# A gated product turned by DMA transposes of its halves instead of by TensorE

## The diff under test

For the 114 jobs that start before the recurrence and its last tile have ended, the product is written to PSUM (`ps_t`, padded to 384 columns), its two f16 halves are made there, untransposed, in the same odd stage, and one DMA transpose of 128 x 768 f16 on SyncE's queue turns both at once into `ht`. The gate writes into one of two buffers that the halves later overwrite. On ScalarE gate and lead stand in the odd stage, the gate ahead of the velocity; on VectorE product and rest stand there too, the product ahead of the next state. TensorE's transposes are gone from these jobs; the 22 jobs of the tail keep them.

```diff
+        halves = [sb(f"halves{i}", [P, 2, len(HK) * P], F16) for i in range(2)]
+        gate_out = [half[:].rearrange("p a h -> p (a h)")[:, 0:2 * H].bitcast(F32) for half in halves]
...
+        padded = ps_t[:].rearrange("p k t -> p (k t)")
+        prod = padded[:, 0:H]
...
+            def halves_turned(pos, j):                                   # SyncE
+                n = pos.jobs(j)
+                sp.wait_ge(s["hts_rdy"], n + 1)
+                if n:
+                    sp.wait_ge(s["y_mm"], n)
+                sp.dma_start_transpose(ht[:].rearrange("p a k t -> p (a k) t"),
+                                       halves[n % 2][:].rearrange("p a h -> p (a h)")).then_inc(s["ht_in"], 16)
...
+                if pos.tile > XTILE:                                     # SyncE, tile_part
+                    halves_turned(pos, -1)
...
+                    if ffn and i in (2, 4):
+                        halves_turned(pos, i // 2 - 1)
+                    if experts and i == 6:
+                        halves_turned(pos, 2)
...
             def hidden_lead(pos, j):                                     # ScalarE
-                act.wait_ge(s["ht_mm"], pos.jobs(j) + 1)
+                n = pos.jobs(j)
+                act.wait_ge(s["h_rdy"], n + 1)
+                act.activation(halves[n % 2][:, 0], padded, ACT.Copy).then_inc(s["hth_rdy"], 1)
...
-                    if chain and i % STAGES:                             # ScalarE, tile_part
-                        velocity(pos, i)
-
-                    if before and i == 0:
-                        hidden_lead(pos, -1)
                     if ffn and i in (1, 3):
                         gate_of(pos, i // 2)
                     if experts and i in (5, 7):
                         gate_of(pos, i // 2)
-                    if ffn and i in (2, 4):
-                        hidden_lead(pos, i // 2 - 1)
-                    if experts and i == 6:
-                        hidden_lead(pos, 2)
+                    if chain and i % STAGES:
+                        velocity(pos, i)
+
+                    if ffn and i in (1, 3) or experts and i in (5, 7):
+                        hidden_lead(pos, i // 2)
...
             def hidden_rest(pos, j):                                     # VectorE
+                n = pos.jobs(j)
+                dve.wait_ge(s["hth_rdy"], n + 1)
+                tt(halves[n % 2][:, 1], padded, halves[n % 2][:, 0], ALU.subtract).then_inc(s["hts_rdy"], 1)
...
-                    if ffn and i == 3 or experts and i == 7:             # VectorE, ahead of next_state
+                    if ffn and i in (1, 3) or experts and i in (5, 7):
                         hidden(pos, i // 2)
...
-                    if ffn and i == 1 or experts and i == 5:             # VectorE, behind next_state
-                        hidden(pos, i // 2)
...
-                    if before and i == 0:
-                        hidden_rest(pos, -1)
-                    if ffn and i in (2, 4):
-                        hidden_rest(pos, i // 2 - 1)
-                    if experts and i == 6:
-                        hidden_rest(pos, 2)
+                    if ffn and i in (1, 3) or experts and i in (5, 7):
+                        hidden_rest(pos, i // 2)
...
             def up_of(pos, j, x, weights):                               # TensorE
+                if pos.jobs(j):
+                    pe.wait_ge(s["h_rdy"], pos.jobs(j))
...
             def down_of(pos, j, weights, first=True, final=True):
-                pe.wait_ge(s["hts_rdy"], pos.jobs(j) + 1)
+                n = pos.jobs(j)
+                if n < TURNED:
+                    pe.wait_ge(s["ht_in"], 16 * (n + 1))
+                else:
+                    pe.wait_ge(s["hts_rdy"], n + 1)
...
-                        turn_of(pos, 0)                                  # and turn_of of the jobs 1, 2, 3
```

More of the change, by code:

```diff
@@ L137 @@
 JOB_OF += [JOBS0[TILES + 1] + x for x in range(SLOTS - XFIRST)]
+TURNED = JOBS0[TILES + 1]
+assert TURNED % 2 == 0
 class Pos:
@@ L198, in build @@
         qp = sb("qp", [P, 2, NC, P], F16)
-        hid = sb("hid", [P, H])
+        halves = [sb(f"halves{i}", [P, 2, len(HK) * P], F16) for i in range(2)]
+        gate_out = [half[:].rearrange("p a h -> p (a h)")[:, 0:2 * H].bitcast(F32) for half in halves]
+        hid = gate_out[0]
         ht = sb("ht", [P, 2, len(HK), P], F16)
@@ L225, in build @@
         todo = sb("todo", [1, 2 * SLOTS], I32)
-        tok = [sb(f"tok{i}", [P, 1], I32) for i in range(TAGS)]
+        toks = sb("toks", [P, TAGS], I32)
+        tok = [toks[:, i:i + 1] for i in range(TAGS)]
         ws = [cols[:, 6 + i:7 + i] for i in range(TAGS)]
@@ L246, in build @@
                  "qsum psum1 psum3 psum3a psum4 qh_rdy qp_rdy "
-                 "up_mm sg_rdy h_rdy ht_mm hth_rdy hts_rdy y_mm lg_mm sc_rdy route "
+                 "up_mm sg_rdy h_rdy ht_in ht_mm hth_rdy hts_rdy y_mm lg_mm sc_rdy route "
                  "chosen_rdy rank_mm idx_rdy list_rdy list_mm todo_rdy "
@@ L319, in piece_lo @@
             eng.scalar_tensor_tensor(lo, raw, SW, hi, ALU.mult, ALU.subtract).then_inc(s["w_lo"], 1)
-        first_buf = first_buf + [qp[:].rearrange("p a b c -> p (a b c)").bitcast(F32), hid[:]]
+        first_buf = first_buf + [qp[:].rearrange("p a b c -> p (a b c)").bitcast(F32), hid]
         first_pieces = [(coupling[:, k, :], N, cw[:, 0, k, :], cw[:, 1, k, :]) for k in range(NC)]
@@ L367, in expert_tags_in @@
                 tag_in = s[f"tag_in{slot % TAGS}"]
-                sp.dma_start(tok[slot % TAGS][:].bitcast(F32), xs[bass.ds(row, P), N:N + 1],
+                sp.dma_start(tok[slot % TAGS].bitcast(F32), xs[bass.ds(row, P), N:N + 1],
                              allow_slow_non_contiguous=True).then_inc(tag_in, 16)
@@ L452, in _ @@
             third_job = tile_part(ENDING, False, True, True, True)
+            pos = tail_pos(0)
+            halves_turned(pos, -1)
             sp.wait_ge(s["todo_rdy"], len(GROUPS))
-            pos = tail_pos(0)
             expert_rows_in(pos, 1, rows_of(pos, 1, 2)[1])
@@ L557, in add_result @@
                 pool.indirect_dma_start(
-                    out=out[:, :], out_offset=bass.IndirectOffsetOnAxis(ap=tok[pos.xjobs(x) % TAGS][:, 0:1], axis=0),
+                    out=out[:, :], out_offset=bass.IndirectOffsetOnAxis(ap=tok[pos.xjobs(x) % TAGS], axis=0),
                     in_=y[pos.xjobs(x) % 2][:], in_offset=None, compute_op=ALU.add).then_inc(s["y_free"], 16)
@@ L630, in gate_of, with turned_lead @@
             def gate_of(pos, j):
-                act.wait_ge(s["up_mm"], pos.jobs(j) + 1)
-                act.activation(hid[:], ps_g[:, 0:H], ACT.Silu, scale=1.0 / (SW * SX)).then_inc(s["sg_rdy"], 1)
-            def hidden_lead(pos, j):
-                act.wait_ge(s["ht_mm"], pos.jobs(j) + 1)
+                n = pos.jobs(j)
+                act.wait_ge(s["up_mm"], n + 1)
+                if pos.tile > TILES:
+                    act.wait_ge(s["ht_in"], 16 * (TURNED - 1))
+                elif n >= 2:
+                    act.wait_ge(s["ht_in"], 16 * (n - 1))
+                act.activation(hid if pos.tile > TILES else gate_out[n % 2], ps_g[:, 0:H], ACT.Silu, scale=1.0 / (SW * SX)).then_inc(s["sg_rdy"], 1)
+            def hidden_lead(pos, j):
+                n = pos.jobs(j)
+                act.wait_ge(s["h_rdy"], n + 1)
+                act.activation(halves[n % 2][:, 0], padded, ACT.Copy).then_inc(s["hth_rdy"], 1)
+            def turned_lead(pos, j):
+                act.wait_ge(s["ht_mm"], pos.jobs(j) - TURNED + 1)
                 act.activation(ht[:, 0], ps_t[:], ACT.Copy).then_inc(s["hth_rdy"], 1)
@@ L699, in tail_part @@
                     weighted(pos, x - 1, x - 1)
-                    hidden_lead(pos, x)
+                    turned_lead(pos, x)
             for n in range(TILES + 1):
@@ L948, in hidden, with turned_rest @@
                 dve.wait_ge(s["sg_rdy"], pos.jobs(j) + 1)
-                stt(hid[:], ps_u[:, 0:H], SH / (SW * SX), hid[:], ALU.mult, ALU.mult).then_inc(s["h_rdy"], 1)
+                last = pos.tile > TILES
+                stt(hid if last else prod, ps_u[:, 0:H], SH / (SW * SX), hid if last else gate_out[pos.jobs(j) % 2],
+                    ALU.mult, ALU.mult).then_inc(s["h_rdy"], 1)
             def hidden_rest(pos, j):
+                n = pos.jobs(j)
+                dve.wait_ge(s["hth_rdy"], n + 1)
+                tt(halves[n % 2][:, 1], padded, halves[n % 2][:, 0], ALU.subtract).then_inc(s["hts_rdy"], 1)
+            def turned_rest(pos, j):
                 dve.wait_ge(s["hth_rdy"], pos.jobs(j) + 1)
@@ L1014, in tail_part @@
                     hidden(pos, x)
-                    hidden_rest(pos, x)
+                    turned_rest(pos, x)
             dve.wait_ge(s["set_up"], 1)
@@ L1161, in tile_part @@
                         down_of(pos, 0, shared(0), final=False)
-                        turn_of(pos, 1)
                     if last and i == 3:
@@ L1170, in tile_part @@
```

(3 more changed lines are left out.)

## The program it belongs to

```python
def _rk4_step(q, p, drive, coupling, bias): ...      # 4 derivatives, each with tanh(q) @ coupling.T
q_trace = scan(_rk4_step, (cond, cond), x)           # 64 steps of 64 x 512: the state is the FFN's input
xf = q_trace.reshape(4096, 512)
yg = xf @ shared_gw.T                                # 512 -> 2 * 704
y, g = split(yg, 2)
shared = (silu(g) * y) @ shared_dw.T                 # 704 -> 512
scores = sigmoid(xf @ gate_w.T)                      # 8 experts, the top 2 of scores + gate_bias
for e in range(8):
    g_e, u_e = split(xf @ up_w[e].T, 2)              # 512 -> 2 * 352
    h = silu(g_e) * u_e
    out = out + (h @ down_w[e].T) * we[:, None]
return x + shared + out
```

## Where the time went without the edit

| | |
|---|---|
| time, median of 3 runs | 1387.6 us (1387.35 to 1388.84) |
| profiled execution: time, span | 1387.69 us, 1386.0 us |
| PE busy | 1230.2 us, 89% |
| DVE, ACT, POOL busy | 1068.4, 641.0, 838.6 us |
| 110 to 320 us: PE busy, granted clock | 150.68 of 210 us, 0.86 |
| 320 to 1150 us: PE busy, granted clock | 806.25 of 830 us, 1.00 |
| gate (ACT L633), product (DVE L949), mean | 459, 518 ns |
| halves in the tile at 800 us: ACT L637, DVE L953 | 0.48 to 0.49, 0.54 to 0.55 us |

### One profiled run, no edit

The page is one execution under the profiler, slowest core; times in us unless marked ns, Lnnn a source line. Parts: engine busy times, 40 slices in busy tenths (PEclk is TensorE's granted clock), DMA queues, the critical chain, the costliest instruction groups (busy, mean ns, idle before and its releaser), DMA issues.

```text
span 1386.0 us, 45976 instructions
## 1 busy us (share of the span) xinstructions
PE 1230.2 (89%) x17700; PEld 879.6 (63%) x17700; DVE 1068.4 (77%) x3018; ACT 641.0 (46%) x1662; POOL 838.6 (61%) x1004
## 2 busy tenths in 40 slices
PE   3676667768999999999999999999999999989996
PEld 3555555555677676767676767677777777645553
DVE  7898898898888897889787888888888888631111
ACT  4655555554444544444444544444544454312221
POOL 5666767676666656665666675766666665542222
PEclk9898888899999999999999999999999999999999
DMA  7332324122433334343434343434344334355554
GB/s 250 128 93 93 116 88 131 36 55 55 79 79 63 79 58 94 52 90 58 86 61 94 63 92 54 94 63 89 68 78 78 72 75 64 85 154 83 86 83 62
DMA packets 172357, 117.19 MB, mean 85 GB/s; under 512 B 136112, under 2 KB 144432, under 8 KB 170864
## 3 DMA queue, kind: packets, MB, share of 16 engines
q1 hardware_dynamic: 156016, 76.16, 24.7%
q0 software_dynamic: 16128, 38.09, 13.7%
HBM read 39.95 MB, written 47.00 MB: 63 GB/s over the span
## 4 chain that ended last, share of the span: by engine, by line
PE 58%; DVE 22%; issue 6%; POOL 6%; ACT 6%; DMA 1%; SPq 0%; POOLq 0%; DVEq 0%
PE ps_g L1071 14%; PE ps_u L1071 14%; PE ps_y L1085 10%; PE ps_rk L1047 6%; PE ps_rk L1052 6%; PE ps_rk L1048 6%; POOL expert_rows L539 2%; DVE tanh L760 2%; DVE th L810 2%; DVE arena L319 2%; PE ps_t L1078 2%; DVE q L785 2%; DVE tanh L747 2%; DVE base L766 2%; ACT th L610 1%
## 5 line engine op out<-in xcount | busy, mean ns | idle before, releaser
L1047 PE MATMUL ps_rk<-th,cw 128*128 128x64 f16 x4096 | 282.3, 195 | 99.2 <-ACT th L610 87.8
L1047 PEld LDWEIGHTS ps_rk<-th,cw 128*128 128x128 f16 x4096 | 262.6, 99 | 118.3 <-ACT th L610 96.2
L1085 PE MATMUL ps_y<-arena,ht 128*128 (+3 forms) x1224 | 293.3, 385 | 1.8 <-DVE ht L953 1.6
L1048 PE MATMUL ps_rk<-th,cw 128*128 128x64 f16 x4096 | 282.0, 195 | 0.0
L1071 PE MATMUL ps_g<-arena 128*128 x864 | 261.2, 315 | 12.5 <-issue 6.3
L512 POOL TENSOR_TENSOR vel<-q,p 128x256 f32<-128x256 f32 x256 | 229.2, 895 | 60.5 <-DVE q L785 44.6
L523 POOL TENSOR_TENSOR p<-p,vel 128x256 f32<-128x256 f32 x192 | 143.7, 748 | 196.3 <-DVE base L766 119.0
L1048 PEld LDWEIGHTS ps_rk<-th,cw 128*128 128x128 f16 x4096 | 257.2, 99 | 6.4
L1071 PE MATMUL ps_u<-arena 128*128 x864 | 261.0, 315 | 0.0
L1071 PE MATMUL ps_g<-arena,qp 128*128 128x352 f16 x768 | 233.8, 317 | 0.0
L1071 PE MATMUL ps_u<-arena,qp 128*128 128x352 f16 x768 | 233.4, 317 | 0.0
(11 more groups left out here) (138 smaller groups left out, 2281.0 us busy)
## 6 DMA issues: line engine op xcount, KB each, us to landing
arena<-in_up SPq DMA_DIRECT2D x10, 1408.0 KB, 7.5
result<-res SPq DMA_DIRECT2D x33, 256.0 KB, 2.0
drv<-in_drive SPq DMA_DIRECT2D x64, 128.0 KB, 2.2
res<-in_rows SPq DMA_DIRECT2D x32, 256.0 KB, 3.7
arena<-in_down SPq DMA_DIRECT2D x20, 256.0 KB, 5.1
arena<-in_down SPq DMA_DIRECT2D x10, 192.0 KB, 6.1
arena<-expert_rows SPq DMA_TRANSPOSE x72, 4.1
tok<-expert_rows SPq DMA_DIRECT2D x72, 0.5 KB, 1.8
```

Source lines behind the costliest of these rows:

```text
L1047: mm(ps_rk[:, o], lo, th[:, 0, k], start=o == k == 0, stop=False)
L1048: mm(ps_rk[:, o], hi, th[:, 0, k], start=False, stop=False)
L1085: last = mm(ps_y[:], ht[0:hn, a, k], weights(hn, b, UP + k * N, N), start=first and k == 0 and a == b, stop=final and k == len(HK) - 1 and ...
```

## Expected

The prediction took TensorE to set the pace from about 320 us. Its terms, 58 + 8 - 8 - 4 - 6 = 48 us gained, gave 1339 us, 8 in 10 between 1318 and 1368 us; chance of slower 0.10.

## On the chip

Run time went up by 2.1%.

The changed kernel takes 1417.18 us (median of 4 runs, 1415.36 to 1418.34), a ratio of 1.021 to the kernel before, 95% interval 1.0198 to 1.0222. The profiled execution has a span of 1413.6 us. The prediction was 1339 us.

A forecast was written before the change was run, and what follows sets the result against it.

The forecast's parts named there:

- Time taken off TensorE there comes off the end, as long as the recurrence still arrives in time.: From about 320 us TensorE sets the pace, so three transposes fewer per job give 58 us over 100 jobs.
- the spare time, 0.4 us: In an odd stage the tanh half was ready at 807.08, while the next chain started only at 807.83.
- 0.585 us each: Cost on TensorE of one job's three fp32 transposes, waiting included: 50.9 us for 87 jobs between 400 and 1200 us.
- 8 us back: Product and first half ahead of the next state and tanh cost 0.2 us, more where routing shares VectorE: 8 us lost.
- The DMA turn hides.: Turns land 4.4 to 5.5 us after the second half, down projection starts about 6.5 after; late landings cost some 4.
- turns that land too late: Slower case: turns 1.5 us too late for 100 down projections, 150 us lost, about 1490 us; half as late, 1415.
- 8 us more gained: On ScalarE the gate, moved ahead of the velocity, is no longer held up by GpSimd's sends: 8 us gained.
- The last tile: No chain covers the turn there: nearly 3 us on each of four jobs, less their transposes, 6 us lost.

## Looking back

### Why the prediction was wrong

A stage runs from the start of one chain on TensorE (the tanh times the coupling matrix) to the start of the next. Four stages are a step of the recurrence, which stages 3 and 7 end, and eight are a tile. Tiles go in pairs, as GpSimd sends rows in every second one, the odd tile of the pair; times of two tiles or of a stage are means over seven pairs.

**The main cause.** The change made the two f16 halves of the product in the short odd stage instead of the long even one. In the odd stages that end a step of the recurrence, VectorE has no room for its half, the next tanh comes later, and TensorE's chain waits for it. Two kernels show the price that differ in nothing else, and that have neither transposes on TensorE nor DMA turns: with the halves in the odd stage 1419.0 us, with the halves in the even stage 1383.3 us, 75.19 against 72.05 us for two tiles.

About half of these 3.14 us is the waiting itself, and the other half is TensorE's clock, which falls to 1.2 of its 2.4 GHz behind the waits. With the halves in the odd stage TensorE waited 1.08 us ahead of the chain of stage 4 in the odd tile and 1.01 us within it, the clock fell, and the chain's second part and the up projection behind it took 5.62 us. With the halves in the even stage the two waits were 0.70 and 0.93 us, the clock stayed at 2.4 GHz, and the same work took 4.06 us. The prediction had no term for the clock.

The whole way, each kernel with one thing more: before 1387 us; without the transposes 1384; with product and gate as the change has them 1383; with the halves in the odd stage 1419; with the DMA turns 1417.

How it looks on VectorE. First the changed kernel, around the end of a step, then TensorE in the chain that follows, from the timeline (start us, duration us, engine, line, operation, and in brackets the idle time before it and what ended it):

```profile
794.65 0.70 DVE L831 TENSOR_SCALAR p<-p 128x256 f32<-128x256 f32 x1
795.27 0.55 DVE L983 TENSOR_TENSOR halves<-ps_t,halves 128x384 f16<-128x384 f32 x1
795.74 0.41 DVE L837 SCALAR_TENSOR_TENSOR th<-tanh,th 128x256 f16<-128x256 f32 x1
...
796.21 0.64 PE L1079 MATMUL ps_rk<-th,cw 128*128 128x64 f16 x16 [0.34 <-DVE th L837]
```

Then the kernel before, the same place and the even stage behind it:

```profile
781.23 0.71 DVE L804 TENSOR_SCALAR p<-p 128x256 f32<-128x256 f32 x1
781.85 0.41 DVE L810 SCALAR_TENSOR_TENSOR th<-tanh,th 128x256 f16<-128x256 f32 x1
...
785.04 0.54 DVE L953 TENSOR_TENSOR ht<-ps_t,ht 128x384 f16<-128x384 f32 x1
785.85 0.42 DVE L810 SCALAR_TENSOR_TENSOR th<-tanh,th 128x256 f16<-128x256 f32 x1 [0.26 <-ACT tanh L613]
```

In the kernel before, two sums of p fill the odd stage right up to the tanh's second half at 781.85. In the even stage VectorE has to wait for ScalarE's tanh anyway, and the half of the product lies in that wait with 0.26 us to spare. The changed kernel has the half between the sums and the tanh's second half, the instructions follow each other without a gap, and TensorE stands idle for 0.34 us until `th` comes. Moving it behind the tanh's second half, in the same odd stage, did not help (1425.3 us against 1417.2; two tiles took 75.09 against 75.14 us): other stages grew by what stage 4 gained.

**"Time taken off TensorE there comes off the end, as long as the recurrence still arrives in time."** This step failed, at its condition. TensorE's work and the loop of the recurrence were nearly equally long, so a busy share of nine tenths told of one limit and hid the other. With the transposes left out of the kernel before and nothing put in their place, the ratio was 0.998 (0.9969 to 0.9991): 3 us, where the prediction counted 58. Two tiles went from 72.96 to 72.59 us, though eight stages had each lost about 0.33 us of TensorE's work; between 400 and 1150 us the wait for the tanh rose from 10.8 to 33.2 us. The prediction read the spare time, 0.4 us, from one odd stage in the middle of a step. At the end of stage 3, which ends a tile's first step, there is none: in the kernel before, TensorE already waited there for the next tanh, 0.26 us in the even tile and 0.77 us in the odd one, and without the transposes 0.90 and 2.23 us.

**"0.585 us each" for the transposes of a job.** Mis-sized: what comes off TensorE's path is 0.33 us a job. The busy time of a group counts the modelled end of a pipelined matmul, and what follows starts before that end. The chain of waits of the kernel before counts by what can start next (start us, us):

```profile
779.22 1.94 PE ps_y L1085 x9
781.16 0.33 PE ps_t L1078 x3
```

The same 0.33 us stands in the timeline that the prediction used: transposes at 807.50, next chain at 807.83. It was taken for a duration of 0.49 us plus a wait. The Trainium skill says in "Perfetto Trace Analysis", "Identifying the Most-Contended Engine", that matmul busy time is not a good measure of how close TensorE is to its roofline, because pipelined instructions look smaller in the trace. That it is not a good measure agrees here; the direction does not, as the three transposes look larger, 0.49 us of busy time for 0.33 us of the path.

**"8 us back" for product and first half ahead of the tanh.** This step failed too, and it is what made the kernel slower and not just as fast. The prediction set 0.2 us for the product and the first half against 0.4 us to spare, took 8 us in all for the places where routing steps share VectorE, and put the second half, which the change sets ahead of the tanh's second half on VectorE, at nothing without a reason. The two halves cost 35.7 us by the pair of kernels above. Product and gate in their new places cost nothing in sum: with both the kernel without transposes or turns took 1383.3 us, and 1383.9 us with both in their old places.

**"The DMA turn hides."** Right. TensorE waited 1.0 us for turned products in the whole execution, and the order of the change with its DMA left out took as long as with it (1419.0 us, with the DMA 1417.2). So the strongest way to a slower kernel that the prediction named, turns that land too late, is not what happened; the kernel got slower in another way, and that its 1415 us for turns half as late lie near the measured 1417 is chance. The Trainium skill's "SBUF — State Buffer" says in "SBUF: two separate sides" that a DMA and a compute instruction can't slow each other at SBUF's ports. The trace agrees: two tiles take 75.14 us with the turns and 75.19 us without.

**"8 us more gained" by the gate ahead of the velocity.** Not found. In the odd tile, behind GpSimd's sends, stage 3 did shorten, from 5.41 to 4.57 us, but stage 4 behind it grew from 5.10 to 7.68. With the velocity put back ahead of the gate, and nothing else, the changed kernel took 1416.5 us, and stages 3 and 4 took 5.73 and 6.50: the time saved in one stage is spent in the next.

**The last tile.** Predicted to lose 6 us. From the start of the last chain to the end it was 188.4 us before and 190.2 us after, 1.7 us more. The three kernels that have neither transposes nor turns in these jobs lie between 187.8 and 189.7 us, so the 1.7 us is not clear of their scatter.

What stays open: the first half, on ScalarE, and the second, on VectorE, were moved to the even stage together, so their shares of the 35.7 us are not told apart. Nor are those of product and gate, which were only measured together. A kernel with the halves in the even stage and the DMA turn behind them was not tried; the turn would then have less time to land.

### What to carry to other kernels

Before work is taken off the busiest engine, add up the loop that it waits for, in every stage of the period and not in one: here it was as long to within half a per cent, the removal alone brought 3 us where 58 were counted, and work moved onto the engines of the loop cost 35.7 us. Look for the place of moved work where its engine waits for another anyway: the half on VectorE had 0.26 us to spare there, and one stage earlier the halves cost all of that. A wait of the busiest engine can cost more than its length, when the clock falls behind it. Price work on a pipelined engine from start to start along the chain of waits, not by the busy time of its group.

### What the runs showed of the hardware that was not expected

Once in two tiles, after the long waits ahead of and within the chain of stage 4 of the odd tile, the granted clock of the changed kernel fell (nine of ten times; once it was stage 4 of an even tile). The windows of 2 us around one such place (length, then busy us and instructions of PE, PEld, DVE, ACT, POOL, then the granted clock, DMA share and GB/s):

```profile
832.00:834.00 2.00, 0.98 (x26) 0.86 (x23) 1.86 (x6) 0.42 (x1) 0.79 (x2) 0.84 0.15 48
834.00:836.00 2.00, 2.00 (x16) 1.17 (x14) 1.95 (x9) 0.39 (x2) 1.84 (x2) 0.50 0.51 98
836.00:838.00 2.00, 2.00 (x12) 1.22 (x11) 1.22 (x4) 0.66 (x2) 1.69 (x2) 0.81 0.43 167
838.00:840.00 2.00, 2.00 (x41) 1.59 (x39) 0.64 (x2) 0.71 (x2) 0.02 (x1) 1.00 0.26 100
```

TensorE was idle for half of the first window, the clock went to 0.50, which is 1.2 of 2.4 GHz, and the up projection in that stage took 4.95 us, where in the kernel before it takes 3.75. Between 400 and 1220 us the kernel before has no such drop and the changed one has ten; of the two kernels without transposes or turns, the one with the halves in the odd stage has ten and the one with them in the even stage none. So the clock follows from the place of the halves, and its price, some 1.5 us each time, is part of theirs. Fewer drops alone did not make the kernel faster: with the second half moved behind the tanh's second half there were three, and other stages grew.
